# Memory read: the gate network beside the first tiles, scores passed on per group, gated sums of six tiles put off

## The diff under test

Scores of a tile wait for the queries of its own group and no longer for those of all groups and for the gate network; the first two score tiles are copied out between the groups of the front. The steps of the gate are put into iterations 3, 4 and 5 of the loop over tiles, and its two sigmoids are made of an exponential, an addition and a reciprocal. The gated sums of tiles 0 to 5 are taken in iterations 6 and 7, in two runs of three, with two PSUM banks for what was read. The clearing of the query buffer on GpSimd is gone, but for the row of ones, and its other clearing no longer waits for the first group. Some PSUM banks change, and ScalarE prepares the keys ahead of `Ln`.

```diff
--- before.py
+++ after.py
@@ -1214,20 +1214,26 @@
             wT = [cut(NMEM) for _ in range(2)]
             top = [cut(8) for _ in range(2)]
             ntop = [cut(1) for _ in range(2)]
-            den = [cut(1) for _ in range(2)]
-            rden = [cut(1) for _ in range(2)]
-            coef = [cut(1) for _ in range(2)]
-            lrn, var, lv, sig, unc, gate = (cut(NT) for _ in range(6))
+            den, rden, coef = (cut(NT) for _ in range(3))
+            lrn, var, lv, sig, unc, gate, z = (cut(NT) for _ in range(7))
             lsum, lall, linv = (cut(1) for _ in range(3))
             n_ = lambda s: sem("m_" + s)
             UP = 64
             MASK = 64
-
-
-            front = lambda g, k: PS[:, 3 * (g % 2) + k, :]
+            SMALL = -87.0
+
+            LATE = 6
+            RUNS = [[0, 1, 2], [3, 4, 5]] + [[k] for k in range(LATE, NT)]
+            GATED = {LATE + i: r for i, r in enumerate(RUNS[:NT - LATE])}
+            RUN_OF = {k: i for i, r in enumerate(RUNS) for k in r}
+
+            hsT = lambda g: PS[:, g % 2, :]
+            fronts = PS[:, 2, :]
+            learnt = PS[:, 6, 0:NT]
+            mean_of = PS[:, 6, NT:NT + 1]
             score = lambda k: PS[:, 3 + k % 2, :]
-            turned = lambda k: PS[:, 5 + k % 2, :]
-            read = lambda k: PS[:, 7, (k % 4) * D:(k % 4 + 1) * D]
+            turned = lambda k: PS[:, (5, 1)[k % 2], :]
+            read = lambda k: PS[:, (7, 0)[RUN_OF[k] % 2], (k % 3) * D:(k % 3 + 1) * D]
 
             def wait(e, s, value):
                 if value > 0:
@@ -1246,39 +1252,54 @@
                             dve.tensor_tensor(var, var, RS[:, :], ALU.mult).then_inc(n_("var"), 1)
                     dve.wait_ge(n_("lv"), 1)
                     dve.tensor_reduce(lsum, lv, AX_X, ALU.add).then_inc(n_("lsum"), 1)
-                    for g in range(NG):
-                        dve.wait_ge(n_("learned"), g + 1)
-                        dve.tensor_scalar(lrn[:, g * GT:(g + 1) * GT], front(g, 2)[:, 0:GT],
-                                          row("uncb2"), None, ALU.add).then_inc(n_("lrn"), 1)
-
-                    dve.wait_ge(n_("lall"), 1)
-                    dve.tensor_scalar(lall, PS[:, 6, 0:1], 1.0 / T, 1e-6, ALU.mult, ALU.add)\
-                        .then_inc(n_("chain"), 1)
-                    dve.wait_ge(n_("chain"), 2)
-                    dve.reciprocal(linv, lall).then_inc(n_("chain"), 1)
-                    dve.wait_ge(n_("chain"), 3)
-                    dve.tensor_scalar(unc, lv, linv, 0.5, ALU.mult, ALU.mult).then_inc(n_("chain"), 1)
-                    dve.wait_ge(n_("chain"), 4)
-                    dve.wait_ge(n_("sig"), 1)
-                    dve.scalar_tensor_tensor(out=unc, in0=sig, scalar=2.5, in1=unc, op0=ALU.mult, op1=ALU.add)\
-                        .then_inc(n_("chain"), 1)
-                    dve.wait_ge(n_("chain"), 5)
-                    dve.tensor_scalar(unc, unc, 0.0, 5.0, ALU.max, ALU.min).then_inc(n_("unc"), 1)
-                    dve.wait_ge(n_("gate"), 1)
-                    dve.wait_ge(n_("xh"), NG)
+
+                    def uncertainty():
+
+                        dve.wait_ge(n_("learned"), NG)
+                        dve.tensor_scalar(lrn, learnt, row("uncb2"), SMALL, ALU.add, ALU.max).then_inc(n_("lrn"), 1)
+                        dve.wait_ge(n_("lall"), 1)
+                        dve.tensor_scalar(lall, mean_of, 1.0 / T, 1e-6, ALU.mult, ALU.add).then_inc(n_("chain"), 1)
+                        dve.wait_ge(n_("chain"), 2)
+                        dve.reciprocal(linv, lall).then_inc(n_("chain"), 1)
+                        dve.wait_ge(n_("chain"), 3)
+                        dve.tensor_scalar(unc, lv, linv, 0.5, ALU.mult, ALU.mult).then_inc(n_("chain"), 1)
+
+                    def clipped():
+
+                        dve.wait_ge(n_("esig"), 1)
+                        dve.tensor_scalar(sig, sig, 1.0, None, ALU.add).then_inc(n_("chain"), 1)
+                        dve.wait_ge(n_("chain"), 5)
+                        dve.reciprocal(sig, sig).then_inc(n_("chain"), 1)
+                        dve.wait_ge(n_("chain"), 6)
+                        dve.scalar_tensor_tensor(out=unc, in0=sig, scalar=2.5, in1=unc, op0=ALU.mult, op1=ALU.add)\
+                            .then_inc(n_("chain"), 1)
+                        dve.wait_ge(n_("chain"), 7)
+                        dve.tensor_scalar(unc, unc, 0.0, 5.0, ALU.max, ALU.min).then_inc(n_("chain"), 1)
+                        dve.wait_ge(n_("chain"), 8)
+                        dve.tensor_scalar(z, unc, row("gw1"), row("gbias"), ALU.mult, ALU.add).then_inc(n_("chain"), 1)
+                        dve.wait_ge(n_("chain"), 9)
+                        dve.tensor_scalar(z, z, SMALL, None, ALU.max).then_inc(n_("z"), 1)
+
+                    def opened():
+
+                        dve.wait_ge(n_("egate"), 1)
+                        dve.tensor_scalar(gate, gate, 1.0, None, ALU.add).then_inc(n_("chain"), 1)
+                        dve.wait_ge(n_("chain"), 10)
+                        dve.reciprocal(gate, gate).then_inc(n_("gate"), 1)
 
                     def gated(k):
 
                         xs = X[:, k * D:(k + 1) * D]
-                        dve.wait_ge(n_("agg"), k + 1)
+                        dve.wait_ge(n_("agg"), RUNS[RUN_OF[k]][-1] + 1)
                         dve.wait_ge(n_("coef"), k + 1)
-                        dve.scalar_tensor_tensor(out=xs, in0=read(k), scalar=coef[k % 2], in1=xs,
+                        dve.wait_ge(n_("xh"), k // GT + 1)
+                        dve.scalar_tensor_tensor(out=xs, in0=read(k), scalar=coef[:, k:k + 1], in1=xs,
                                                  op0=ALU.mult, op1=ALU.add).then_inc(n_("x"), 1)
 
                     def inverse(k):
 
                         dve.wait_ge(n_("wt"), k + 1)
-                        dve.reciprocal(rden[k % 2], den[k % 2]).then_inc(n_("rden"), 1)
+                        dve.reciprocal(rden[:, k:k + 1], den[:, k:k + 1]).then_inc(n_("rden"), 1)
 
                     def stats_of(k):
                         dve.wait_ge(n_("x"), k + 1)
@@ -1297,42 +1318,47 @@
                             best(k + 1)
                         if k:
                             inverse(k - 1)
-                        if k >= 3:
-                            stats_of(k - 3)
+                        if k == 3:
+                            uncertainty()
+                        if k == 4:
+                            clipped()
+                        if k == 5:
+                            opened()
+                        for j in GATED.get(k - 1, ()):
+                            stats_of(j)
                         dve.wait_ge(n_("top"), k + 1)
 
                         dve.match_replace(rep[u], top[u], sc[k % 3], LOW).then_inc(n_("rep"), 1)
                         dve.wait_ge(n_("rep"), k + 1)
                         dve.wait_ge(n_("ex"), k + 1)
                         dve.scalar_tensor_tensor(out=wt[u], in0=rep[u], scalar=LOW, in1=ex[u], op0=ALU.is_equal,
-                                                 op1=ALU.mult, accum_out=den[u]).then_inc(n_("wt"), 1)
-                        if k >= 2:
-                            gated(k - 2)
+                                                 op1=ALU.mult, accum_out=den[:, k:k + 1]).then_inc(n_("wt"), 1)
+                        for j in GATED.get(k, ()):
+                            gated(j)
                     inverse(NT - 1)
+                    stats_of(NT - 3)
                     for k in range(NT - 2, NT):
                         gated(k)
-                    for k in range(NT - 3, NT):
+                    for k in range(NT - 2, NT):
                         stats_of(k)
 
                 @block.gpsimd
                 def _(pool):
-                    pool.wait_ge(n_("hs"), 1)
                     pool.memset(front_w, 0.0).then_inc(n_("front_clear"), 1)
                     pool.memset(rk[0:MASK + 1], 0.0).then_inc(n_("cleared"), 1)
-                    pool.memset(rq[0:MASK + 1], 0.0).then_inc(n_("cleared"), 1)
-                    pool.wait_ge(n_("cleared"), 2)
-                    pool.memset(rq[MASK:MASK + 1], 1.0).then_inc(n_("cleared"), 1)
-                    pool.wait_ge(n_("cleared"), 3)
-                    for g in range(NG):
-                        pool.wait_ge(n_("hs"), NG)
+                    pool.wait_ge(n_("hs"), NG)
+                    pool.wait_ge(n_("cleared"), 1)
+                    for g in range(NG):
+                        pool.memset(rq[MASK:MASK + 1, g * G:(g + 1) * G], 1.0).then_inc(n_("ones"), 1)
+                    pool.wait_ge(n_("ones"), NG)
+                    for g in range(NG):
                         s_ = slice(g * G, (g + 1) * G)
                         pool.tensor_tensor(X[:, s_], X[:, s_], hs[:, s_], ALU.add).then_inc(n_("xh"), 1)
-                    pool.wait_ge(n_("gate"), 1)
 
                     def coefficient(k):
 
```

(142 more changed lines are left out.)

## The program it belongs to

```python
def memory_read(x, h):            # x, h: [2048, 128]; 512 memory slots, RD = 48, K = 8
    rq = (h @ q_proj_w.T) @ router_w.T
    rk = aux_keys @ router_w.T
    scores = rq @ rk.T / sqrt(48) + reliability_mask
    top_scores, top_idx = top_k(scores, 8)
    agg = softmax(top_scores) @ aux_values[top_idx]
    log_var = log1p(var(h, axis=-1))
    normalized_var = log_var / (mean(log_var) + 1e-6)     # mean over all tokens
    h1 = gelu(h @ unc_w1.T + unc_b1)
    learned = h1 @ unc_w2.T + unc_b2
    uncertainty = clip(0.5 * normalized_var + 2.5 * sigmoid(learned), 0, 5)
    gate = sigmoid(gate_w1 * uncertainty + gate_bias)
    return x + h + gate * agg
```

## Where the time went without the edit

| what | value |
|---|---|
| median of three runs | 1036.85 us |
| profiled execution | 1038.22 us, span 1036.4 us |
| first and last vector instruction of the memory read, in the span | 322.52 and 391.8 us |
| 330 to 345 us: busy PE / DVE / ACT, granted clock | 15.00 / 3.55 / 10.80 us, 0.61 |
| 345 to 393 us: busy PE / DVE / ACT, granted clock | 42.32 / 40.16 / 28.90 us, 0.89 |
| whole span: PE / DVE / ACT / POOL busy | 87% / 53% / 39% / 12% |

### Its profile

How to read it: one execution, slowest core, us unless ns; L and a number is a source line. 1 busy time by engine, 2 the same in 40 slices (tenths; PEclk the granted TensorE clock), 3 DMA queues, 4 the chain that set the end, 5 groups by cost and what they waited for, 6 DMA issues and landing times. The chain is left out here.

```text
span 1036.4 us, 19230 instructions
## 1 busy us (share of the span) xinstructions
PE 897.9 (87%) x7596; PEld 513.9 (50%) x7596; DVE 544.8 (53%) x1419; ACT 407.0 (39%) x735; POOL 126.3 (12%) x298
## 2 busy tenths in 40 slices
PE   4758899999997984887777899999967899999998
PEld 2536655555553662444464555555544343333333
DVE  4563645555524595699546465656335333344433
ACT  2433523444455662211424235555543233333333
POOL 4304110000003013252210110000000000000000
PEclk9969899999997697999788999999989899999999
DMA  5000100000000000000000000000001877777873
GB/s 181 1 1 2 40 1 2 2 2 2 2 2 0 1 1 1 0 1 1 1 29 13 1 3 3 3 3 3 3 17 41 186 168 162 173 172 158 177 177 92
DMA packets 19592, 47.32 MB, mean 46 GB/s; under 512 B 2608, under 2 KB 12848, under 8 KB 15408
## 3 DMA queue, kind: packets, MB, share of 16 engines
q1 hardware_dynamic: 19504, 46.10, 18.3%
HBM read 44.52 MB, written 1.57 MB: 44 GB/s over the span
## 5 line engine op out<-in xcount | busy, mean ns | idle before, releaser
L1088 DVE TENSOR_REDUCE AR<-PS 128x3 f32<-128x384 f32 (+1 forms) x256 | 160.0, 625 | 135.6 <-PE PS L958 73.1
L1175 ACT ACTIVATE AR<-PS 128x384 f32<-128x384 f32 (+1 forms) x256 | 139.2, 545 | 146.8 <-PE PS L958 79.8
L1760 DVE TENSOR_TENSOR AR<-AR 128x512 f32<-128x512 f32 x128 | 88.5, 692 | 149.4 <-ACT AR L1783 136.0
L1797 PE MATMUL PS<-AR 128*128 128x512 f32 x256 | 135.6, 612 | 10.5 <-DVE AR L1760 10.5
L1783 ACT ACTIVATE AR<-PS 128x512 f32<-128x512 f32 x128 | 76.4, 597 | 157.4 <-PE PS L1840 157.3
L1840 PE MATMUL PS<-AR 128*128 128x512 f32 x256 | 131.4, 596 | 0.0
L942 PE MATMUL PS<-KS,QS 32*128 32x256 f32 (+1 forms) x512 | 126.5, 326 | 0.0
L922 PE MATMUL PS<-QS,KS 32*128 32x256 f32 (+1 forms) x512 | 119.9, 313 | 4.5 <-ACT AR L1175 3.1
L933 PE MATMUL PS<-MT,SEL 32*128 32x256 f32 (+1 forms) x512 | 120.0, 313 | 0.0
L922 PEld LDWEIGHTS PS<-QS,KS 32*128 32x128 f32 x512 | 74.9, 183 | 69.1 <-issue 38.0
L1797 PEld LDWEIGHTS PS<-AR 128*128 128x128 f32 x256 | 40.4, 190 | 85.1 <-DVE AR L1760 83.6
(11 more groups left out here) (277 smaller groups left out, 1450.4 us busy)
## 6 DMA issues: line engine op xcount, KB each, us to landing
AR<-gates SPq DMA_DIRECT2D x64, 512.0 KB, 6.4
AR<-in_ctxT SPq DMA_DIRECT2D x8, 256.0 KB, 3.0
AR<-in_wup SPq DMA_DIRECT2D x32, 64.0 KB, 1.8
AR<-in_wdown SPq DMA_DIRECT2D x32, 64.0 KB, 2.0
W<-in_wts SPq DMA_DIRECT2D x2, 768.0 KB, 9.5
X<-in_x SPq DMA_DIRECT2D x4, 256.0 KB, 3.9
out_x<-AR SPq DMA_DIRECT2D x4, 256.0 KB, 2.3
RO<-in_rows SPq DMA_DIRECT2D x1, 738.0 KB, 7.0
```

What stands on the lines that cost most here:

```text
L1088: dve.tensor_reduce(M[b % 2][:, :, pos_], PS[:, a % 3, 0:NCOL].rearrange("p (x c) -> p x c", x=NBLK), AX_X, ALU.max).then_inc(n_("max"), 1)
L1175: act.activation(PT[:, h % 8, 0:NCOL], PS[:, 3 + slot(h) % 3, 0:NCOL], ACT.Exp)\
L1760: dve.tensor_tensor(hw[c % 2], chunk(CB[k % 3], c), si[c % 2], ALU.mult)\
L1797: pe.matmul(acc(c), lhs, hw[c % 2][0:rows_], start=False, stop=True, skip_group_check=True)\
```

## Expected

Bound by a serial chain over all engines before the loop and the vector engine in it; 6.7 earlier start - 2.7 gate steps + 0.5 banks - 0.6 TensorE = 3.9 us saved, giving 1032.9 us, range 1030.2 to 1035.6.

## Measured

Run time went up by 1.3%.

The kernel with the change takes 1052.53 us, the median of four executions (1053.21, 1051.84, 1053.63 and 1043.33), against 1036.89 us before (1035.03 to 1038.08, four executions): a ratio of 1.0133, 95% interval 1.0074 to 1.0192. It was forecast faster and is slower. The profiled execution took 1053.21 us, its span is 1051.5 us.

The account below looks back on a forecast made before the run.

Parts of the forecast that it names:

- the last Gelu of the front: Before the loop: additions make it about 3 us later, faster normalizations give 2.7 us back.
- The mechanism of the gain: Before the loop: scores and maxima of tiles 0 and 1 taken earlier, so first weights start 6.7 us earlier, near 343.3.
- TensorE being slower than VectorE in the first tiles: First tiles of the loop: TensorE at half clock may be slower than the relieved vector engine, costing 0.6 us.
- The gate steps inside the loop: In the loop: twelve small vector steps cost 2.4 us, plus 0.3 us waiting for ScalarE's two exponentials.
- Putting off six gated sums: In the loop: delaying six gated sums only moves them, leaving vector work per tile the same.
- The two banks for what is read: At the end of the read: two read banks save some 0.5 us.
- The normalizations without the large memsets beside them: In the front: with the large GpSimd memsets gone, the twelve normalizations, 6.02 us before, give back 2.7 us.
- The way to the other side: First seven tiles: clock stays at 1.2 GHz, 6 us lost, about 1038.5 us; slower by over 0.2% had chance 0.05.

## Looking back

### Why the prediction was wrong

The forecast was 1032.9 us; measured were 1052.5 us against 1036.9 before. The main cause of the 15.1 us between the two profiles is TensorE's granted clock, in later stages and in the read itself.

**The larger part, 12.2 us, is in stages that the change does not touch, and no step of the forecast looked there.** Near the end of the second cross attention TensorE waits 0.51 us for an exponential. Before, the clock stays at 2.4 GHz through this gap; after, it falls to 1.2 GHz there in the profiled execution, and the stage takes 243.8 us instead of 235.1. The experts behind it then run at 1.2 GHz for 16 us instead of 8, and take 3.5 us more; that the one causes the other is read from the profiles and was not tested. Nothing particular to the change is needed: the kernel before with 4.2 us of idle work added at the end of the read took 1049.3 us in the median (1041.4 to 1053.8), 12.1 us more than the kernel before beside it, of which the idle work itself is 4.2 at most, and its profile shows the same fall at the same gap. The clock is what costs in the cross attention: with five small products put into the gaps of the changed kernel's cross attention the clock held, that stage took 236.7 us, and the whole 1046.5 us. One of the four executions after took 1043.3 us; it has no trace, but its mean clock (0.934 against 0.923 to 0.925) fits with its having been spared most of this.

The Trainium skill, "TensorE: Matmul & The Clock Gate", section "What's actually happening", says that activity is judged in a window that is free-running and does not reset when a kernel starts. The traces agree as far as they go: one gap kept the clock in one program and lost it in another, and executions of one kernel differed (1041.4 us at a mean clock of 0.938 and 1053.8 us at 0.923, with the idle work alone). What decides it in an execution stays open. It is not lateness as such: a program whose cross attention began at 541.3 us kept the clock, and one whose began at 536.0 us lost it.

**The smaller part, 4.7 us, is in the read itself, and here a term was mis-sized.** Step by step:

- The forecast let the last Gelu of the front move to 341.2 us, with 3 us for two score copies, three score products and the `Ln` table load, less 2.7 us for the faster normalizations. It ended at 346.75, or 25.0 us after the stage's first aggregate against 18.35 before: 6.7 us later in the stage, where 0.3 were allowed. This is the step that failed. A score product is two matmuls and takes 2.08 us at 1.2 GHz (below), and every other product of the front stands in the same queue on TensorE; moving two score products and their copies back behind the front took 3.7 us off, more than the 3 us that all the additions were given. The front after ran at 1.2 GHz from end to end, while before it had a spell at the upper level from about 334.5 to 338 us, which a sum that starts from the Gelu of before keeps in it. The 2.7 us of credit did not arrive in full either, as the last item but one tells.

The timeline of the kernel after, TensorE, a front with its score product, without a gap (L1443 transposes, L1449 front product, L1456 hidden layer, L1465 scores):

```profile
337.04 2.08 PE L1465 MATMUL PS<-AR 65*128 65x512 f32 x2
...
338.90 1.06 PE L1443 MATMUL PS<-ident,AR 128*128 128x128 f32 x4
...
339.76 1.91 PE L1449 MATMUL PS<-AR 128*96 128x512 f32 x2
...
341.60 1.86 PE L1456 MATMUL PS<-W,AR 32*128 32x1 f32 x8
```

  The first exponential of the loop stands behind the last Gelu on ScalarE, so early scores bought nothing: the maximum of tile 0 was taken at 333.4 us and that of tile 1 at 339.8, and VectorE then sat idle 7.8 us ahead of the first weights. Those came 27.2 us into the stage instead of 27.4, a gain of 0.3 us where 6.7 were forecast. With ten small products in the front to raise the clock they came at 20.5 us, and with the same ten products the kernel before had them at 27.4: a gain of 6.8 us. With the two score products moved back behind the front, the last Gelu ended 21.3 us into the stage. What makes up the 2.9 us that are still left over the 18.35 of before was not tested. The mechanism of the gain was right; the time of the front on TensorE at 1.2 GHz was not.
- TensorE being slower than VectorE in the first tiles was given 0.6 us. It cost more: the third tile's weights came 3.3 us later than before, after a first tile that was 0.3 us earlier, 3.5 us lost. The hidden layer's last product, the mean and the fourth score product stand ahead of tile 0's transposes on TensorE, and the copies of ScalarE wait in order behind them. In the pair with filled fronts this term is 2.1 us (a lead of 6.8 us at tile 0, of 4.7 at tile 2). A tile's work on TensorE at 1.2 GHz, put at 3.4 us, is 4.3 us from start to start in these traces: 0.85 for the transposes, 1.71 for the value products and 1.71 for the score product.

The timeline of the kernel after, where that shows as ScalarE's wait for the transposes and VectorE's for the scores:

```profile
354.34 0.60 ACT L1412 ACTIVATE AR<-PS 128x512 f32<-128x512 f32 x1 [3.88 <-PE PS L1502]
...
355.45 0.69 DVE L1312 MAX8 AR<-AR 128x8 f32<-128x512 f32 x1 [3.43 <-ACT AR L1396]
```

- The gate steps inside the loop were put at 2.7 us. From the fourth tile's weights to the ninth's took 12.53 us before and 14.62 after: 2.1 us, with eight of the twelve steps and one more gated sum in it. The other four lie ahead of the fourth tile's weights, where TensorE was late anyway, and show as 0.1 us. The size was about right.
- Putting off six gated sums was said only to move them: the loop runs at 2.51 us per tile before and after. Right, as far as these runs tell.
- The two banks for what is read were to save 0.5 us at the end: from the last weights to the next stage took 6.50 us before and 5.76 after. Right.
- The normalizations without the large memsets beside them: 3.16 us against 6.02. That was right as a duration and wrong as a credit to the last Gelu, for the path to the last Gelu of the kernel before did not lead through the normalizations. ScalarE waited there for the last of GpSimd's clears, and copied and applied Gelu without a gap from then until 338.1 us. The timeline of the kernel before:

```profile
330.29 0.63 ACT L1363 ACTIVATE AR<-RO 1x512 f32<-1x512 f32 x1 [2.82 <-POOL AR L1324]
```

  The change took that wait away too, but put the table load of `Ln` ahead of the first copy: the first Gelu ended 10.9 us into the stage after and 11.95 before, 1.1 us earlier. The Trainium skill, "GPSIMD Engine Reference", section "Key points", says that GpSimd shares its SBUF interfaces with VectorE, with contention where VectorE runs in a 2-port mode or has two SBUF inputs. The 2.86 us agree with contention; in which mode the normalizations ran, no row here shows.
- The way to the other side was named as a clock that stays low through the first seven tiles. The clock rose at about 357.5 us, when VectorE was at the third tile, and 2.5 us later than before, so this did not happen. The low clock that mattered was ahead of the loop and 400 us behind it.

The sum of the read is thus -0.3 at the first weights, +3.5 in the first three tiles, +2.1 for the gate steps and -0.7 at the end, with 0.1 of rounding and small steps: +4.7 us. With ten small products in the front the changed kernel takes 1032.0 us, against 1036.6 for the kernel before with the same filling. That this is near the 1032.9 us forecast is no proof of the sum, which was for a kernel without them. And a profile of the kernel before with idle work at the end of the read had a front that was at the upper clock of itself up to 342 us, and its read took 68.3 us without the idle work, close to the 68.1 us of the changed one with the filling. So the two comparisons give 0.2 and 2.8 us for what the change saves in the read, neither of them 3.9; neither pair had exactly the same clock, and the saving at one and the same clock stays open.

### What to carry to other kernels

Price TensorE's work at the clock that the stretch will have, not at the one beside it in the trace: work added to a front that runs at 1.2 GHz costs double (a score product 2.08 us, against 1.02 at 2.4 GHz), and a spell at the upper clock in the trace before may be gone after. Before forecasting a few microseconds, look through all later stages for gaps of TensorE that keep the clock only just; a cross attention that began 0.8 us later took 8.5 us more here, and cheap products in such gaps can hold the clock, if they are few (five did it, nineteen cost all that they gave). The same filling gave 7.7 us to a front that was full of TensorE's work and nothing to one that waited for GpSimd's clears and for ScalarE behind them.

### What was not expected of the hardware

- The same gap of 0.51 us at the same place of the same instructions keeps 2.4 GHz in one program and drops to 1.2 GHz for about 20 us in another; four executions of one kernel differed by up to 12.4 us (1041.41 to 1053.79 us, mean clocks 0.938 and 0.923), while 26 executions of the kernel before, in two sets, lay between 1034.86 and 1038.43 us.
- After the experts' first aggregate the clock rose about 8 us later in four of the profiles and 16 to 19 us later in the other four, and the stage took 265.2 to 266.2 us and 269.7 to 270.6 us with it.
- Ten bf16 products of 512 columns, partly in time in which TensorE had nothing to do, made a stage 7.7 us shorter.
